# Attention and expert layer in one kernel: work moved from VectorE to GpSimd and ScalarE, scatters split in two

**Profiler page.** How to read it: one execution, slowest core, us unless ns; L and a number is a source line. 1 busy time by engine, 2 the same in 40 slices (tenths; PEclk the granted TensorE clock), 3 DMA queues, 4 the chain that set the end, 5 groups by cost and what they waited for, 6 DMA issues and landing times.

```text
span 376.3 us, 9111 instructions
## 1 busy us (share of the span) xinstructions
PE 309.8 (82%) x2792; PEld 237.8 (63%) x2792; DVE 309.4 (82%) x979; ACT 217.1 (58%) x404; POOL 163.6 (43%) x173
## 2 busy tenths in 40 slices
PE   3656989898899988997776879999999999990960
PEld 1232574675656757566455669999899999980420
DVE  2899899999999999999897368888788888770696
ACT  1606548567386573866825546776777767760054
POOL 0000007337064280642704447777767777773000
PEclk9975899999999999999999998999999999995895
DMA  7303002021120121200105128333333231103915
GB/s 235 114 0 85 2 28 93 23 72 64 38 85 29 41 93 34 85 29 3 50 9 119 58 72 174 95 94 104 93 89 89 75 83 56 46 28 104 341 59 167
DMA packets 29545, 29.72 MB, mean 79 GB/s; under 512 B 4396, under 2 KB 25133, under 8 KB 29376
## 3 DMA queue, kind: packets, MB, share of 16 engines
q1 hardware_dynamic: 24960, 20.66, 20.2%
q0 software_dynamic: 4544, 8.54, 6.9%
HBM read 17.34 MB, written 12.75 MB: 80 GB/s over the span
## 4 chain that ended last, share of the span: by engine, by line
DVE 48%; PE 37%; issue 6%; ACT 4%; DMA 3%; DVEq 0%; POOLq 0%; SPq 0%; POOL 0%; ACTq 0%
PE ps L528 14%; PE ps L512 14%; DVE inverse L827 7%; DVE state L796 3%; DVE state L787 3%; PE ps L497 2%; DVE state L768 2%; PE ps L587 2%; DVE bst L883 2%; ACT x L633 2%; DVE both L819 1%; DVE aq L809 1%; DVE gated L833 1%; DVE bst L1290 1%; DVE num L805 1%
## 5 line engine op out<-in xcount | busy, mean ns | idle before, releaser
L1367 POOL DMA_INDIRECT routed_y<-ys,unit_id x78 | 82.5, 1058 | 29.0 <-issue 24.9
L1344 POOL DMA_INDIRECT sorted_x<-rows,slot x64 | 70.2, 1098 | 18.6 <-issue 18.3
L439 PEld LDWEIGHTS ps<-sh_raw,hid 128*128 128x128 f32 x512 | 65.2, 191 | 14.3 <-ACT hid L654 4.9
L439 PE MATMUL ps<-sh_raw,hid 128*128 128x128 f32 x512 | 67.4, 277 | 3.2 <-ACT hid L654 3.2
L512 PE MATMUL ps<-ux,rt_w 128*128 128x256 f16 x468 | 58.8, 276 | 1.0 <-ACT ux L660 1.0
L654 ACT ACTIVATE hid<-ps 128x512 f32<-128x512 f32 x64 | 37.4, 597 | 37.5 <-PE ps L430 37.4
L528 PE MATMUL ps<-rt_w,hid_h 128*128 x624 | 57.0, 220 | 0.2
L1257 DVE SCALAR_TENSOR_TENSOR hid_l<-hid,hid_h 128x512 f16<-128x512 f32 x78 | 54.3, 696 | 2.7
L528 PE MATMUL ps<-rt_w,hid_l 128*128 x312 | 54.5, 219 | 0.0
L528 PEld LDWEIGHTS ps<-rt_w,hid_h 128*128 128x128 f16 x624 | 49.8, 98 | 1.5 <-issue 0.5
L430 PE MATMUL ps<-x1t,sh_w 128*128 128x512 f16 x192 | 50.5, 378 | 0.0
(11 more groups left out here) (161 smaller groups left out, 487.3 us busy)
## 6 DMA issues: line engine op xcount, KB each, us to landing
xs<-sorted_x SPq DMA_DIRECT2D x39, 132.0 KB, 2.4
stage<-in_w_rt SPq DMA_DIRECT2D x8, 512.0 KB, 3.4
rt_w<-routed_y SPq DMA_DIRECT2D x8, 512.0 KB, 7.5
xt<-in_xT SPq DMA_DIRECT2D x8, 256.5 KB, 3.2
out<-base SPq DMA_DIRECT2D x8, 256.0 KB, 2.4
routed_y<-ys,unit_id POOLq DMA_INDIRECT x78, 2.4
sorted_x<-pad SPq DMA_DIRECT2D x9, 132.0 KB
sh_raw<-in_w_sh SPq DMA_DIRECT2D x1, 1024.0 KB, 6.8
```

What stands on the lines that cost most here:

```text
L439: mm = nc.tensor.matmul(Y[:, t * C:(t + 1) * C], HID[f % 4][:, t * P:(t + 1) * P], sh_raw[:, 1, f * P:(f + 1) * P], start=(f == 0 and t == ...
L1344: g_.indirect_dma_start(sorted_x, bass.IndirectOffsetOnAxis(ap=slot[c.par][:, k, t:t + 1].bitcast(U32), axis=0), rows[c.par][:, t, :], Non ...
L1367: g_.indirect_dma_start(routed_y, bass.IndirectOffsetOnAxis(ap=unit_id[:, n % MR, k:k + 1].bitcast(U32), axis=0), ys[n % YR][:, k, :], Non ...
```

**Starting point.**

| what | value |
|---|---|
| median of three runs | 378.19 us |
| the profiled execution: its time, its span | 378.15 us, 376.3 us |
| PE, DVE, ACT, POOL busy | 309.8, 309.4, 217.1, 163.6 us |
| 84 to 108 us: PE, DVE, ACT, POOL busy | 21.67, 23.22, 15.55, 10.73 us |
| 108 to 132 us: PE, DVE, ACT, POOL busy | 21.55, 23.04, 15.61, 10.63 us |
| DVE 128x512 f32 multiply (L800), mean | 685 ns |
| DVE reciprocal 128x256 (L827), mean | 1746 ns |
| stage<-in_w_rt, issue to landing | 3.4 us |
| granted TensorE clock, 340 to 376 us | 0.74 |

**Task.**

```python
# attention (RWKV v4)
xk = x * time_mix_k + xx * (1.0 - time_mix_k)       # xx: x one token earlier; xv, xr the same way
k, v, r = xk @ W_key.T, xv @ W_value.T, xr @ W_receptance.T
def step(carry, kv_t):                              # per token, carry = (p, q, o)
    no = max(o, u + kt); A = exp(o - no); Bc = exp(u + kt - no)
    y = (A * p + Bc * vt) / (A * q + Bc)
    no2 = max(w + o, kt); A2 = exp(w + o - no2); B2 = exp(kt - no2)
    return (A2 * p + B2 * vt, A2 * q + B2, no2), y
x = layernorm(x + (sigmoid(r) * y) @ W_output.T)
# experts: 2 shared, 8 routed of which each token takes 2
raw = x @ centroids.T
top_idx = top_k(sigmoid(raw + routing_bias), 2)
top_w = softmax(sigmoid(raw)[top_idx])
shared = sum(gelu(x @ Wfc_sh[n].T) @ Wproj_sh[n].T for n in range(2))
routed = sum(top_w[j] * (gelu(x @ Wfc_r[e].T) @ Wproj_r[e].T) for j, e in enumerate(top_idx))
x = layernorm(x + shared + routed)
```

**Patch.**

- VectorE no longer makes the attention numerator (`ap_`, `num`): GpSimd does, in one multiply and two half adds, once `both` is there.
- The low weight halves go from one VectorE instruction on the unscaled stage to a ScalarE pass that scales the stage in place and two GpSimd subtractions.
- GpSimd's eight scatters of a chunk are four and four: pick 0 in one step, pick 1 in the next.
- x of a chunk is loaded ahead of weights that wait.
- The late table is made in twelve pieces between the units' splits.
- Chunk 0's final sum is made by VectorE from the loaded rows; the split of the last normalisation changes.

```diff
 SyncE
+            def load_weights(c):
...
                 if not first:
-                    sp.wait_ge(w_low, c.n - 1)
+                    sp.wait_ge(w_low, c.n * 2 - 2)
...
+            load_x(Chunk(1, 0))
+            load_x(Chunk(1, 1))
+            load_weights(Chunk(1, 0))
+            with sp.Fori(2, CHUNKS // 2) as h:
+                load_x(Chunk(h, 0))
+                load_weights(Chunk(h - 1, 1))
+                load_x(Chunk(h, 1))
+                load_weights(Chunk(h, 0))
+            load_weights(Chunk(CHUNKS // 2 - 1, 1))
 TensorE
-                            pe.wait_ge(w_low, E)
+                            pe.wait_ge(w_low, 2 * E)
...
-            for k in range(CHUNKS):
+            for k in range(1, CHUNKS):
                 sum_results(k)
 ScalarE, high_weights
+                act.wait_ge(w_high, c.n + 1)
+                nc.scalar.activation(stage[c.par][:, :], stage[c.par][:, :], ACT.Copy, scale=SW).then_inc(w_scaled, 1)
 VectorE
-                    numerator_a(c)
                     join(c)
-                    numerator_b(c)
...
                 for i in range(2):
                     half = slice(i * CH // 2, (i + 1) * CH // 2)
                     v.reciprocal(inverse[:, half], both[:, half]).then_inc(inverse_done, 1)
-                    if i == 0:
-                        dve.wait_ge(num_done, c.n + 1)
-                    elif q is not None:
+                    if i == 1 and q is not None:
                         choose_max(q)
+                    dve.wait_ge(num_done, c.n * 2 + i + 1)
...
-                    late_units()
-                if c is not None:
-                    low_weights(c)
-                    split_rows(c)
                 if q is not None:
                     add_shared(q)
+                if c is not None:
+                    split_rows(c)
...
                 unit_split(n - 1)
+                if n <= 12:
+                    late(n - 1)
...
+            def add_first():
+
+                dve.wait_ge(yl_in[0], 16)
+                rows_0 = base[:, 0:TILES, :]
+                v.tensor_tensor(rows_0, rows_0, yl[0][:, :, 0:C], ALU.add).then_inc(first_done, 1)
+                dve.wait_ge(first_done, 1)
+                v.tensor_tensor(rows_0, rows_0, yl[0][:, :, C:2 * C], ALU.add).then_inc(total_done, 1)
...
-            final_norm(2, [lambda: finish(1, 3), lambda: finish(1, 4), lambda: finish(1, 5)])
+            final_norm(2, [lambda: finish(1, 5)])
 GpSimd
+            def numerators(c):
+
+                pool.wait_ge(p_done, c.n + 1)
+                pool.wait_ge(bv_done, c.n + 1)
+                pool.wait_ge(both_done, c.n + 1)
+                g_.tensor_tensor(ap_[:, :], expd[:, 0, 1, :], state[c.par][:, 1, 0:CH], ALU.mult).then_inc(ap_done, 1)
+                pool.wait_ge(ap_done, c.n + 1)
+                for i in range(2):
+                    half = slice(i * CH // 2, (i + 1) * CH // 2)
+                    if i == 1:
+                        pool.wait_ge(gated_done, c.n * 2 + 1)
+                    g_.tensor_tensor(num[:, half], ap_[:, half], bv[:, half], ALU.add).then_inc(num_done, 1)
+
+            def low_weights(c):
+
+                high, low = (rt_w[:, bass.ds(c.n, 1), s, :].rearrange("p a n -> p (a n)") for s in range(2))
+                pool.wait_ge(w_high, c.n + 1)
+                pool.wait_ge(w_scaled, c.n + 1)
+                for i in range(2):
+                    half = slice(i * FF, (i + 1) * FF)
+                    g_.tensor_tensor(low[:, half], stage[c.par][:, half], high[:, half], ALU.subtract).then_inc(w_low, 1)
...
+            def step(c, q, p):
+                if c is not None:
+                    numerators(c)
+                if p is not None:
+                    scatter(p, 1)
+                if q is not None:
+                    if c is None:
+                        low_weights(q)
+                    row_fields(q)
+                    scatter(q, 0)
+                    if c is not None:
+                        low_weights(q)
...
+                step(Chunk(h, 0), Chunk(h - 1, 1), Chunk(h - 1, 0))
+                step(Chunk(h, 1), Chunk(h, 0), Chunk(h - 1, 1))
+            step(None, Chunk(CHUNKS // 2 - 1, 1), Chunk(CHUNKS // 2 - 1, 0))
+            scatter(Chunk(CHUNKS // 2 - 1, 1), 1)
...
-FIN_ACT = [4, 4, 4, 3, 2, 2, 2, 1]
+FIN_ACT = [4, 4, 4, 4, 4, 3, 2, 1]
```

More of the change, by code:

```diff
@@ L220, in build @@
         w_high = sem("w_high")
+        w_scaled = sem("w_scaled")
         w_low = sem("w_low")
@@ L299, in build @@
         yl_in = [sem(f"yl_in{i}") for i in range(CHUNKS)]
+        first_done = sem("first_done")
         total_done = sem("total_done")
@@ L316, in _, with load_x @@
         def _(sp):
-            def load_chunk(c):
+            def load_x(c):
                 first = isinstance(c.half, int) and c.half == 0
@@ L323, in load_chunk @@
                 sp.dma_start(xt[c.par][:, :], src.rearrange("p a n -> p (a n)")).then_inc(xt_in[c.par], 16)
+            def load_weights(c):
+                first = isinstance(c.half, int) and c.half == 0
                 if not first:
-                    sp.wait_ge(w_low, c.n - 1)
+                    sp.wait_ge(w_low, c.n * 2 - 2)
                 sp.dma_start(stage[c.par][:, :],
@@ L330, in _ @@
             sp.dma_start(vec[:, :], vecs).then_inc(att_in, 16)
-            load_chunk(Chunk(0, 0))
+            load_x(Chunk(0, 0))
+            load_weights(Chunk(0, 0))
             sp.dma_start(consts[:, :], kf).then_inc(consts_in, 16)
@@ L337, in _ @@
             sp.dma_start(sh_raw[:, :, :], w_sh).then_inc(shared_in, 16)
-            load_chunk(Chunk(0, 1))
+            load_x(Chunk(0, 1))
+            load_weights(Chunk(0, 1))
             sp.wait_ge(pad_made, 2)
             sp.dma_start(sorted_x[DUMP:DUMP + UT, :].rearrange("(k p) c -> p k c", p=P), pad[:, :, :]).then_inc(pads_out, 16)
-            with sp.Fori(1, CHUNKS // 2) as h:
-                load_chunk(Chunk(h, 0))
-                load_chunk(Chunk(h, 1))
+            load_x(Chunk(1, 0))
[7 more added lines that the diff above has]
+            load_weights(Chunk(CHUNKS // 2 - 1, 1))
             def end_pads():
@@ L583, in sum_results @@
                 pe.wait_ge(yl_in[k], 16)
-                if k >= 4:
+                if k > 4:
                     pe.wait_ge(total_done, k - 3)
@@ L796, in scan_q @@
                 v.tensor_tensor_scan(S[:, 2, 1:CH + 1], expd[:, 1, 0, :], expd[:, 0, 0, :], S[:, 2, 0:1], ALU.mult, ALU.add).then_inc(q_done, 1)
[L798 to L805, removed]
             def old_part(c):
@@ L897, in split_rows @@
                                            op0=ALU.mult, op1=ALU.subtract).then_inc(rows_done, 1)
[L899 to L904, removed]
             def take_logits(c):
@@ L1096, in made @@
                 dve.wait_ge(table, links[0])
[L1098 to L1119, removed]
             def unit_places(g):
@@ L1185, in early, with late @@
                     v.memset(unit_w[:, :], 0.0).then_inc(table_ready, 1)
[L1187 to L1191, removed]
+            def late(i):
+                U, at = GU[1], OFF[1]
+                iota = consts[:, K_IU:K_IU + U]
                 made()
[L1193 to L1203, removed]
@@ new lines, in late @@
+                if i == 0:
+                    dve.wait_ge(counted_done, 2)
+                    link(v.tensor_tensor(tile_i[:, :], counts[1][:, :], consts[:, K_EN:K_EN + E], ALU.add))
+                    link(v.tensor_scalar(done_row[:, :], done[:, 0:1], float(UT), None, ALU.mult))
+                elif i == 1:
+                    link(v.tensor_scalar(tile_n[:, :], tile_i[:, :], UT.bit_length() - 1, None, ALU.logical_shift_right))
+                elif i == 2:
+                    link(v.tensor_copy(tile_t[:, :], tile_n[:, :]))
+                elif i == 3:
+                    link(v.tensor_tensor(tile_f[:, :], tile_t[:, :], done[:, 0:E], ALU.subtract))
+                    link(v.tensor_scalar(room[:, :], tile_t[:, :], -float(UT), float(CAP), ALU.mult, ALU.add))
+                elif i == 4:
+                    link(v.tensor_tensor_scan(cum[:, :], ones8[:, :], tile_f[:, :], 0.0, ALU.mult, ALU.add))
+                    link(v.scalar_tensor_tensor(out=skip[:, :], in0=done[:, 1:E + 1], scalar=float(UT), in1=room[:, :],
+                                                op0=ALU.mult, op1=ALU.add))
+                elif i == 5:
+                    link(v.tensor_tensor(past[:, 0:U, :], iota.unsqueeze(2).to_broadcast([P, U, E]),
+                                         cum[:, :].unsqueeze(1).to_broadcast([P, U, E]), ALU.is_ge))
+                elif i == 6:
+                    link(v.tensor_reduce(unit_e[:, at:at + U], past[:, 0:U, :], AX_X, ALU.add))
+                    link(v.tensor_tensor(past_r[:, 0:U, :], past[:, 0:U, :],
+                                         skip[:, :].unsqueeze(1).to_broadcast([P, U, E]), ALU.mult))
+                elif i == 7:
```

(40 more changed lines are left out.)

**After the run.** Change in run time: +2.1%.

The changed kernel took 386.35 us (median of four, 385.31 to 389.1) beside 378.44 us for the kernel before (also four runs): ratio 1.0209, 95% interval 1.0161 to 1.0258. It is slower, by 2.1%, with 1.6% at the lower end of the interval.

The account below looks back on a forecast made before the run. It took a 24.4 us loop through GpSimd's low halves and the weights load to bound the steps. 378.2 + 2 (steps) + 4 (wait before the units) - 3 (end) gave about 381 us; it predicted 380.5, range 374 to 387.

Parts of the forecast that it names:

- 213 to 216: Before the routed units: GpSimd has the eighth low half near 213 to 216 us, where VectorE gave it at 202.2.
- net +4: Before the routed units: the later eighth low half, less 1 to 2 us for the late table off VectorE, costs 4 us.
- the loop: In each chunk's step: GpSimd's scatters, low halves, next weights load, ScalarE's high half and pass, then attention take 24.4 us.
- The term of +2 us: Over six chunk steps: they lose what they could win, -1 to +6 us, say 2 us slower.
- -3 us predicted: At the kernel's end: chunk 0's sum on VectorE and fewer normalised rows there save 3 us.
- VectorE taking chunk 0 saves up to 2.3 us: At the end: TensorE sums three chunks in 6.88 us; VectorE summing chunk 0 saves up to 2.3 us.
- up to 1 us: At the end: four fewer normalised rows on VectorE save up to 1 us.
- shrink by up to 1.2 us: In each chunk's step: despite more work taken off VectorE, TensorE lets the step shrink by about 1.2 us at most.

**Why the prediction was right in its range and wrong in three of its terms.**

The prediction gave 380.5 us in a range of 374 to 387, with no clear change as likeliest. The measured 386.35 us lies 0.65 us inside the edge of the range, one of its four runs (389.1 us) beyond it, and is clearly slower; that the range held was partly luck. The steps were to cost 2 us, the wait before the routed units 4, and the end to save 3: 381 us.

**The main cause was foreseen, and sized too small.** The loss is TensorE's wait for the eighth low weight half ahead of unit 0. GpSimd makes it only after two groups of four scatters and the seventh, and has it at 216.2 us; the prediction said 213 to 216. TensorE waits 8.06 us there, unit 1's matmuls start 7.8 us later than before, and later stages neither give back nor add more than a microsecond. With only the last two halves put back on VectorE the kernel took 381.6 us, ratio 1.0045 in place of 1.0209: 6.2 of the 7.9 us are this wait, and unit 0's matmuls started 6.5 us earlier (209.92 in place of 216.43). The failed step is "net +4": it took the early side of its own span, and took off 1 to 2 us for the late table moved out of the way. TensorE's wait for VectorE after the last shared expert did fall, from 1.94 to 0.56 us. But from unit 0's matmuls to unit 1's are 16.0 us in both kernels, as the matmuls between ran in part at half speed: unit 0's twelve took 2.74 us where they had taken 1.48. They were not slow for the long wait alone. TensorE had idled 2.11 us for VectorE's last rows and 1.12 us for ScalarE just before, and from 205.0 to 207.7 us the granted clock was already down to 0.77 of full speed, then 0.50 (the 1.2 GHz level). With the last two halves on VectorE, and with all eight there, the wait is gone, and after idle times of 2.5 and 1.1 us the clock was 0.50 too and unit 0's matmuls took the same 2.74 us. In the kernel before, idle times of 1.71 and 1.12 us left it at 1.00; that kernel paid later, with 2.77 us for unit 1's. The late table was not run alone, and what it is worth is open.

**The steps: the sum was near, the mechanism was wrong.** The prediction had a loop close through GpSimd's scatters, the low halves, the weights load and ScalarE, and hold the step at 24.4 us. The step was 24.1 us (23.8 before) and ScalarE did wait 1.7 to 1.8 us for the load, just as the loop would show. But with four stage buffers that wait vanished and the step stayed at 24.2 us. With the low halves ahead of the scatters it vanished too, and the step grew to 25.5 us, the kernel to 394.32 us. With all eight halves on VectorE the step took 23.4 us and the kernel 377.36 us (ratio 0.9937). In the mean of the same four steps it was 24.2 us with the low halves on GpSimd, 23.6 with them back on VectorE and 23.9 before the change.

In place of the loop VectorE's rows show two costs. First, it stands still beside GpSimd's arithmetic: the scan of `state` took 2.01 us for 1.28, a two-column copy 1.13 us for 0.28, which is 0.7 to 0.9 us in each of these steps. Second, VectorE now waits 0.5 to 0.8 us for TensorE before it adds the shared experts; in the kernel before the low half and the split of the rows stood there, with the low halves back on VectorE the low half alone, and in both the wait was nil. Together the two are 1.2 to 1.7 us a step, more than the 1.12 us that the low half took. With the low halves ahead of the scatters that wait was nil too, but VectorE was held for 2.7 us (2.86 us for a 128x4 subtraction that takes 0.17), and that step is the longest. No run has the first cost at its size without the second. ScalarE's second pass over the stage was not run alone either. But with four stage buffers it is still there, and TensorE waits for the gelus in front of the shared experts' second matmuls only 4.1 us in the whole execution (3.2 before the change, 10.9 in the changed kernel), with the step as long as ever.

The term of +2 us came out at about zero by the traces, since the first steps gained what these lost: the join of the second chunk's attention (`both`) starts 2.1 us earlier (43.61 against 45.68), and the last chunk's at the same time (189.6 against 189.4). Which part of the change brought the 2.1 us no run shows.

In both examples the instruction held has its inputs in SBUF; `b2v` and `bv`, with one input from PSUM, took 0.68 us at 109.1 and 109.7 us beside the same GpSimd work as they do alone, and the reciprocals beside GpSimd's numerators their usual 1.75 us. The Trainium skill, SBUF — State Buffer, section "Who interferes with whom", says this: a VectorE instruction with two SBUF inputs competes with a GpSimd instruction that reads SBUF, one in a two-port mode competes with GpSimd too, and the one that comes second is blocked for the other's whole instruction. With that rule the trace agrees for the scan, `b2v`, `bv` and the reciprocals. It differs in the order and the length. With the last two halves made in a row ahead of the scatters, a 128x4 subtraction on VectorE took 5.12 us, though by its record it started 0.6 us before the first of the four GpSimd instructions, and it ended only with the last.

**Moving the wait.** With the last two halves made ahead of the scatters the kernel took 385.79 us. The low half was there in time, but VectorE, held for about 5 us in the norm of the last chunk, gave its rows 4.6 us later, and unit 0's matmuls started only 1.4 us earlier. On GpSimd these halves had no free place among those tried: late they stop TensorE, early they stop VectorE.

**The end: -3 us predicted, nothing measured.** With the end put back as it was the kernel took 387.08 us, ratio 1.0202 against 1.0209. The step "VectorE taking chunk 0 saves up to 2.3 us" divided 6.88 us of chain by three equal sums. The sums are not equal as VectorE sees them: its adds in the kernel before start at 351.13, 352.84 and 354.56 us after a start at 347.65, so the first took 3.5 us and each further one 1.7. Now the first sum is chunk 1's, begins one load later and still takes some 3.5 us. The step "up to 1 us" for the normalised rows moved them to ScalarE, whose last group of 5.49 us then ended the kernel.

**The numerators** cost VectorE a wait of 0.31 us for GpSimd's first half in the step read, against 1.29 us freed. They sit beside VectorE's reciprocals, which GpSimd does not hold. Yet with only the low halves put back the step was no more than 0.2 to 0.5 us shorter than before the change (23.6 against 23.9 us over four steps, 23.4 against 23.8 over the last two). The prediction had TensorE let it shrink by up to 1.2 us; where the rest went is open.

**What to carry to other kernels.**

Before giving work to a second engine, ask when its result is first needed and what stands ahead of it in that engine's queue: here the last result, ready 14 us later than before, stopped TensorE for 8 us. Ask too what the work taken away was covering: by VectorE's rows the low half had filled a wait of 0.5 to 0.8 us for TensorE, and with it gone VectorE stood idle there. GpSimd arithmetic relieves VectorE only while VectorE runs instructions that it does not hold; put it beside a reciprocal, not beside the norm's two-input instructions. A wait that looks like a closed loop may be filled slack: take it away alone, here with more buffers, before building a sum on it.

**What the runs showed of the hardware that was not expected.**

An instruction of VectorE held by GpSimd counts as busy in the profile: 128x4 elements took 5.12 us, 128x2 took 1.13 us. In the changed kernel a shift of 128x8 elements for the early table took 2.68 us in the last chunk's attention (0.16 before). VectorE's busy time thus hides the loss, and the length of a tiny instruction gives it away.

GpSimd's arithmetic took 1.09 us for a 128x512 f32 multiply (VectorE 0.69), 0.73 us for a 128x256 add and 1.16 us in the mean for a 128x512 subtraction with an f16 input.

GpSimd's hold, the same 128x2 addition ahead of its scatters, took 0.94 us in the mean before and 0.19 us after, with 0.48 us of issue behind it in place of 0.15. In the kernel with the low halves back on VectorE it took 1.03 us again in the steps. Why is open.
